# Two gated graph layers with a residual layer norm: statistics instructions in the norm, another gate order in the last row block

### What does this kernel compute?

```python
def _ggc(x, adj, W, wih, whh, bih, bhh):
    m = adj @ (x @ W)
    gi = m @ wih.T + bih
    gh = x @ whh.T + bhh
    i_r, i_z, i_n = jnp.split(gi, 3, axis=-1)
    h_r, h_z, h_n = jnp.split(gh, 3, axis=-1)
    r = jax.nn.sigmoid(i_r + h_r)
    z = jax.nn.sigmoid(i_z + h_z)
    n = jnp.tanh(i_n + r * h_n)
    return (1.0 - z) * n + z * x

h = relu(_ggc(x, adj, W1, ...))
y = x + relu(_ggc(h, adj, W2, ...))
out = (y - mean(y)) / sqrt(var(y) + 1e-5)
```

### What was edited?

The norm's mean and variance come from one `bn_stats` for each of the eight groups of 64 features of a partition and one `bn_aggr` for each; a small addition puts the epsilon on. The centring needs only the mean, and the sum of squares goes. In the last row block the gates are made in the order r, z, n instead of r, n, z. `LENGTH` and the needs of the steps change with it.

```diff
-              FLUSH=2.9, CLOSE=2.9, OPEN=1.4, SUM=1.4, PRE=1.5, MIX=1.45, NORM=1.4, VAR=0.9, LAST=4.6,
-              NEXT_X=0.8, KEEP_V=1.3, CENTER=2.5, ROOT=4.0, GATES=2.85, TURN=0.75)
+              FLUSH=2.9, CLOSE=2.9, OPEN=1.4, SUM=1.4, PRE=1.5, MIX=1.45, NORM=3.0, LAST=3.4,
+              NEXT_X=0.8, KEEP_V=1.3, CENTER=1.1, ROOT=4.0, GATES=2.85, TURN=0.75)
...
+        z_before_n = 0.95 if row is rows[-1] else 0.0
         add("SIG_R", row, (("GATES", i), -1.85), *one("PRE"), *one("SIG_R"))
-        add("PRE", row, (("GATES", i), -0.95), (("SIG_R", i),), *one("TANH"), *one("PRE"))
-        add("SIG_Z", row, (("GATES", i),), *one("MIX"), *one("SIG_Z"))
+        add("PRE", row, (("GATES", i), z_before_n - 0.95), (("SIG_R", i),), *one("TANH"), *one("PRE"))
+        add("SIG_Z", row, (("GATES", i), -z_before_n), *one("MIX"), *one("SIG_Z"))
...
             def norm(row):
...
-                dve.tensor_reduce(stats[:, n, 0, :], summed(row), AX.X, ALU.add).then_inc(mean_ready, 1)
-
-            def variance(row):
-                n = row.index - N1
-                if row is not rows[-1]:
-                    dve.wait_ge(squares_ready, n + 1)
-                then_next(dve.tensor_reduce(stats[:, n, 2, :], squared(row), AX.X, ALU.add))
-                dve.tensor_scalar(stats[:, n, 3, :], stats[:, n, 2, :], 1.0 / D, EPS, ALU.mult, ALU.add).then_inc(var_ready, 1)
+
+                for t in range(KT):
+                    ins = dve.bn_stats(moments[:, n % 2, t, :], summed(row)[:, t, :])
+                then_next(ins)
+                for t in range(KT):
+                    ins = dve.bn_aggr(stats[:, n, t, :], moments[:, n % 2, t, :])
+                ins.then_inc(mean_ready, 1)
+                dve.wait_ge(mean_ready, n + 1)
+                dve.tensor_scalar(root[:, n, :], stats[:, n, :, 1], EPS, None, ALU.add).then_inc(var_ready, 1)
 
             def scale_last(row):
                 n = row.index - N1
-                dve.wait_ge(mean_ready, n + 1)
-                then_next(dve.tensor_scalar(stats[:, n, 1, :], stats[:, n, 0, :], 1.0 / D, None, ALU.mult))
-                then_next(dve.tensor_tensor(summed(row), summed(row), spread(stats[:, n, 1, :]), ALU.subtract))
-                then_next(dve.tensor_tensor(squared(row), summed(row), summed(row), ALU.mult))
-                variance(row)
+                dve.tensor_tensor(summed(row), summed(row), spread(stats[:, n, :, 0]), ALU.subtract).then_inc(centered, 1)
+                dve.wait_ge(centered, n + 1)
                 dve.wait_ge(root_ready, n + 1)
-                dve.tensor_tensor(summed(row), summed(row), spread(stats[:, n, 0, :]), ALU.mult).then_inc(norm_ready, 1)
+                dve.tensor_tensor(summed(row), summed(row), spread(root[:, n, :]), ALU.mult).then_inc(norm_ready, 1)
...
             def center(row):
                 n = row.index - N1
                 pool.wait_ge(mean_ready, n + 1)
-                then_next(pool.tensor_scalar(stats[:, n, 1, :], stats[:, n, 0, :], 1.0 / D, None, ALU.mult))
-                then_next(pool.tensor_tensor(summed(row), summed(row), spread(stats[:, n, 1, :]), ALU.subtract))
-                pool.tensor_tensor(squared(row), summed(row), summed(row), ALU.mult).then_inc(squares_ready, 1)
+                pool.tensor_tensor(summed(row), summed(row), spread(stats[:, n, :, 0]), ALU.subtract).then_inc(centered, 1)
...
+                order = "rzn" if row is rows[-1] else "rnz"
+                for gate in order:
+                    if gate == "z" and turned[0] > N1:
+                        pe.wait_ge(h_taken, turned[0] - N1)
```

More of the change, by code:

```diff
@@ L49 @@
 LENGTH = dict(ODD=1.2, SAVE=1.3, V=1.3, SIG_R=0.7, SIG_Z=1.4, TANH=0.75, RELU=0.65, KEEP=0.65,
-              FLUSH=2.9, CLOSE=2.9, OPEN=1.4, SUM=1.4, PRE=1.5, MIX=1.45, NORM=1.4, VAR=0.9, LAST=4.6,
-              NEXT_X=0.8, KEEP_V=1.3, CENTER=2.5, ROOT=4.0, GATES=2.85, TURN=0.75)
+              FLUSH=2.9, CLOSE=2.9, OPEN=1.4, SUM=1.4, PRE=1.5, MIX=1.45, NORM=3.0, LAST=3.4,
+              NEXT_X=0.8, KEEP_V=1.3, CENTER=1.1, ROOT=4.0, GATES=2.85, TURN=0.75)
 ENGINE = dict(GATES="PE", TURN="PE", ODD="ACT", V="ACT", SIG_R="ACT", SIG_Z="ACT", TANH="ACT", RELU="ACT", KEEP="ACT",
               SAVE="DVE", FLUSH="DVE", CLOSE="DVE", OPEN="DVE", SUM="DVE", PRE="DVE", MIX="DVE", NORM="DVE",
-              VAR="DVE", LAST="DVE", NEXT_X="POOL", KEEP_V="POOL", CENTER="POOL", ROOT="POOL")
+              LAST="DVE", NEXT_X="POOL", KEEP_V="POOL", CENTER="POOL", ROOT="POOL")
 Unit = namedtuple("Unit", "n kind q row chunk part tiles halves load held run first last")
@@ L232, in order_steps @@
                 add("CENTER", row, (("NORM", i),), *one("CENTER"))
-                add("VAR", row, (("CENTER", i),), *one("VAR"))
-                add("ROOT", row, (("VAR", i),), *one("ROOT"))
+                add("ROOT", row, (("CENTER", i),), *one("ROOT"))
     for u in units:
@@ L358, in gated_graph_layers @@
         fresh = sb("fresh", [P, HALF])
-        stats = sb("stats", [P, NB, 4, KT])
+        moments = sb("moments", [P, 2, KT, 6])
+        stats = sb("stats", [P, NB, KT, 2])
+        root = sb("root", [P, NB, KT])
         minus_half = sb("minus_half", [P, KT])
@@ L404, in gated_graph_layers @@
         mean_ready = sem("mean_ready")
-        squares_ready = sem("squares_ready")
+        centered = sem("centered")
         var_ready = sem("var_ready")
@@ L440, in summed @@
             return part[:, row.q, :].rearrange("p (t d) -> p t d", d=D)
-        def squared(row):
-            return xr[:, row.q, :, :]
         def by_row(bank):
@@ L526, in sigmoid_z @@
             def sigmoid_z(row):
-                act.wait_ge(gates_ready, 3 * row.index + 3)
+                act.wait_ge(gates_ready, 3 * row.index + (2 if row is rows[-1] else 3))
                 if row.index:
@@ L671, in pre_tanh @@
             def pre_tanh(row):
-                dve.wait_ge(gates_ready, 3 * row.index + 2)
+                dve.wait_ge(gates_ready, 3 * row.index + (3 if row is rows[-1] else 2))
                 dve.wait_ge(r_ready, row.index + 1)
@@ L735, in _ @@
                     norm(what)
-                if step == "VAR":
-                    variance(what)
                 if step == "LAST":
@@ L782, in center, with take_root @@
                 pool.wait_ge(mean_ready, n + 1)
-                then_next(pool.tensor_scalar(stats[:, n, 1, :], stats[:, n, 0, :], 1.0 / D, None, ALU.mult))
-                then_next(pool.tensor_tensor(summed(row), summed(row), spread(stats[:, n, 1, :]), ALU.subtract))
-                pool.tensor_tensor(squared(row), summed(row), summed(row), ALU.mult).then_inc(squares_ready, 1)
-            def root(row):
+                pool.tensor_tensor(summed(row), summed(row), spread(stats[:, n, :, 0]), ALU.subtract).then_inc(centered, 1)
+            def take_root(row):
                 n = row.index - N1
                 pool.wait_ge(var_ready, n + 1)
-                pool.tensor_tensor(stats[:, n, 0, :], stats[:, n, 3, :], minus_half[:, :], ALU.pow).then_inc(root_ready, 1)
+                pool.tensor_tensor(root[:, n, :], root[:, n, :], minus_half[:, :], ALU.pow).then_inc(root_ready, 1)
             def scale(row):
                 n = row.index - N1
+                pool.wait_ge(centered, n + 1)
                 pool.wait_ge(root_ready, n + 1)
-                pool.tensor_tensor(summed(row), summed(row), spread(stats[:, n, 0, :]), ALU.mult).then_inc(norm_ready, 1)
+                pool.tensor_tensor(summed(row), summed(row), spread(root[:, n, :]), ALU.mult).then_inc(norm_ready, 1)
                 pool.wait_ge(norm_ready, n + 1)
@@ L806, in _ @@
                 if step == "ROOT":
-                    root(what)
+                    take_root(what)
                     scale(what)
                 if step == "LAST":
-                    root(what)
+                    take_root(what)
         @block.tensor
@@ L879, in gates @@
                     pe.wait_ge(z_less_ready, i)
[L880 to L891, removed]
+                order = "rzn" if row is rows[-1] else "rnz"
+                for gate in order:
+                    if gate == "z" and turned[0] > N1:
+                        pe.wait_ge(h_taken, turned[0] - N1)
+                    for h in row.halves:
+                        if gate == "r":
+                            done = pe.matmul(r_acc[own(h), :], weights[:, 0:D], g_in[:, cols(h)], start=True, stop=True)
+                        if gate == "z":
+                            done = pe.matmul(z_acc[own(h), :], weights[:, D:2 * D], g_in[:, cols(h)], start=True, stop=True)
+                        if gate == "n":
+                            pe.matmul(ni_acc[own(h), :], weights[0:D, 2 * D:3 * D], g_in[0:D, cols(h)], start=True, stop=True)
+                            done = pe.matmul(nh_acc[own(h), :], weights[D:P, 2 * D:3 * D], g_in[D:P, cols(h)],
+                                             start=True, stop=True)
+                    done.then_inc(gates_ready, 1)
```

### What did one profiled run look like?

One profiled execution on the slowest core, in us unless ns is written; L12 is line 12 of the kernel. 1 busy time (PEld: TensorE's weight loads), 2 busy tenths in 40 slices (PEclk: granted clock), 3 DMA queues, 4 the chain that ended last, 5 costly groups with the idle time before them and its releaser, 6 DMA issues.

```text
span 993.4 us, 10482 instructions
## 1 busy us (share of the span) xinstructions
PE 952.5 (96%) x4424; PEld 334.0 (34%) x4424; DVE 202.7 (20%) x298; ACT 79.7 (8%) x125; POOL 74.9 (8%) x86
## 2 busy tenths in 40 slices
PE   5689999999989999999999999999999999999994
PEld 1234434443433443333333333333333333333331
DVE  0013232212112102111111131012310121236366
ACT  1020020002002001000200010000110000212131
POOL 2000000000000000000000000000000000017345
PEclk9999999999999999999999999999999999999997
DMA  9999999999999999999969999999979999999980
GB/s 362 420 421 421 421 420 421 420 422 420 421 421 420 421 421 421 366 416 421 420 250 393 423 421 420 368 409 422 420 325 374 394 422 421 421 421 423 421 352 32
DMA packets 55757, 393.09 MB, mean 396 GB/s; under 512 B 6400, under 2 KB 6432, under 8 KB 8608
## 3 DMA queue, kind: packets, MB, share of 16 engines
q1 hardware_dynamic: 54288, 388.26, 94.8%
q0 software_dynamic: 1424, 4.17, 1.1%
HBM read 390.31 MB, written 2.10 MB: 395 GB/s over the span
## 4 chain that ended last, share of the span: by engine, by line
PE 63%; issue 29%; DMA 5%; POOL 2%; ACT 0%; DVE 0%; POOLq 0%; SPq 0%; DVEq 0%; ACTq 0%
PE shared_acc L853 32%; PE open_acc L853 15%; PE ni_acc L853 3%; PE nh_acc L853 3%; PE r_acc L853 3%; PE z_acc L853 3%; DMA ring<-adj_t 2%; DMA x_keep<-x_pack 2%; PE ni_acc L884 1%; PE z_acc L890 1%; PE r_acc L881 1%; POOL z_gate L773 1%; DMA bias<-biases 1%; PE z_acc L910 0%; PE ni_acc L910 0%
## 5 line engine op out<-in xcount | busy, mean ns | idle before, releaser
L853 PE MATMUL shared_acc<-ring,hr 128*64 128x512 f32 x968 | 382.0, 593 | 0.0
L853 PE MATMUL shared_acc<-ring,xr 128*64 128x512 f32 x776 | 338.5, 592 | 1.1 <-DMA ring<-adj_t 1.1
L853 PE MATMUL open_acc<-ring,xr 128*64 128x512 f32 x896 | 205.2, 598 | 18.5 <-DMA ring<-adj_t 18.5
L853 PEld LDWEIGHTS shared_acc<-ring,xr 128*64 128x64 f32 x776 | 105.7, 137 | 214.8 <-issue 214.2
L853 PEld LDWEIGHTS shared_acc<-ring,hr 128*64 128x64 f32 x968 | 119.3, 137 | 26.1 <-issue 25.7
L853 PEld LDWEIGHTS open_acc<-ring,xr 128*64 128x64 f32 x896 | 71.7, 137 | 141.6 <-issue 141.2
L773 POOL TENSOR_TENSOR z_gate<-z_gate,x_keep 128x512 f32<-128x512 f32 (+1 forms) x9 | 11.4, 1267 | 824.5 <-ACT z_gate L530 824.5
L523 ACT ACTIVATE r_gate<-r_acc,bias_sum 128x512 f32<-128x512 f32 (+1 forms) x17 | 11.7, 687 | 643.9 <-PE r_acc L881 643.9
L853 PE MATMUL open_acc<-held,xr 128*64 128x512 f32 x248 | 55.8, 594 | 4.6 <-DMA held<-adj_t 4.6
L853 PE MATMUL open_acc<-ring,hr 128*64 128x512 f32 x256 | 57.1, 593 | 0.0
L853 PE MATMUL r_acc<-ring,hr 128*64 128x512 f32 x168 | 51.8, 592 | 0.0
(11 more groups left out here) (100 smaller groups left out, 575.6 us busy)
## 6 DMA issues: line engine op xcount, KB each, us to landing
ring<-adj_t SPq DMA_DIRECT2D x337, 1024.0 KB, 16.8
held<-adj_t SPq DMA_DIRECT2D x31, 1024.0 KB, 16.4
xr<-x_rows SPq DMA_DIRECT2D x8, 256.0 KB, 17.8
x_keep<-x_pack POOLq DMA_DIRECT2D x8, 256.0 KB, 6.7
out<-part POOLq DMA_DIRECT2D x7, 256.0 KB, 6.4
out<-part SPq DMA_DIRECT2D x1, 256.0 KB, 2.0
part<-wih_t POOLq DMA_DIRECT2D x2, 48.0 KB, 5.9
w_gate<-whh_t POOLq DMA_DIRECT2D x2, 48.0 KB, 6.2
```

The costliest lines, as they stand in the source:

```text
L853: done = pe.matmul(pairs[pair][h][own(to), :], (hr if by_h else xr)[:, u.chunk, j, :], tile_of(u, t, h), start=(u.n, at) in sum_begins, st ...
```

### How fast was the old version?

| | before |
|---|---|
| median of 3 executions | 993.72 us (993.35 to 994.35) |
| the profiled execution, its own time | 995.16 us |
| its span in the profile | 993.4 us |
| TensorE (PE) busy | 952.5 us, 96% of the span |
| VectorE (DVE) busy | 202.7 us, 20%, 298 instructions |
| ScalarE (ACT) busy | 79.7 us, 8% |
| GpSimd (POOL) busy | 74.9 us, 8%, 86 instructions |
| mean granted TensorE clock | 0.993 |
| memory traffic over the span | 395 GB/s |

### What happened to the run time?

Run time stayed within half a per cent, up by 0.47%.

The changed kernel took 998.96 us (median of 6 executions, 997.81 to 999.66), the kernel before 993.68 us in the same comparison: a ratio of 1.0047, with a 95% interval of 1.0036 to 1.0057. By the ratio it is slower by some 4.7 us. The profiled execution took 999.45 us, its span is 997.7 us against 993.4.

The account below looks back on a forecast made before the run. TensorE, gapless until about 972 us, was taken as the bound, leaving unabsorbed delays and the tail: 0.4 us for gates plus 0.3 to 1.0 for the mix, nothing in the tail, about 0.6 over 993.7, so 994.3 us (992.6 to 995.7).

Parts of the forecast that it names:

- TensorE has no gap until about 972 us: Whole kernel: TensorE runs gapless until about 972 us, so only delays it cannot absorb and the 20 us tail count.
- The last closing sum moves by 0.3 to 1 us: Before the tail: longer VectorE norms delay the mix before the last closing sum by 0.3 us, 1 if the addition is held up.
- some 2 us more work on VectorE for each row block: Row blocks before the last: VectorE gets some 2 us more work each, so normalisation ends 1 to 2 us later.
- The small addition of epsilon is held up beside GpSimd's centring: Before the last closing sum: the addition may be held up, as at 0.96 us before, making the mix's delay 1 us.
- The statistics take 0.23 and 0.17 us each, 3.2 us in all, so the tail gains nothing: Last row block: eight bn_stats and eight bn_aggr, 3.2 us plus a 0.17 us addition, against 3.27 us before; no gain.
- The gates in the order r, z, n cost 0.4 us: Last row block: n comes at about 979.8 instead of 978.2 us, delaying pre-tanh sum, tanh and mix; about 0.4 us.
- The other side, 992.6 us, if the statistics overlap: Tail: overlapping bn instructions take some 0.1 us each, statistics 1.8 us, closing sum spared; 992.6 us, no separate chance given.

### Why was the prediction wrong?

The main cause: the change altered the order in which the engines do their steps, the prediction took that order as it was, and the new order costs 4.4 us. (Row blocks are numbered from 0 to 16 in the order in which they are closed; 16 is the last.) The new table says 1.1 us for GpSimd's centring instead of 2.5, and the variance step between centring and root is gone. The order is built by a greedy rule that gives a free engine whatever is ready first. With these lengths the root, scaling and store of a finished row block (4.0 us in the table, and on nobody's path there) are ready a little ahead of GpSimd's product of z and the old state for the next mix, and go first. Because the product is then late, the rule puts the mix of row block 14 behind the closing sum of block 15 on VectorE, and the turn of block 14 into rows behind the gates of block 15 on TensorE. From there the norm of block 14, the mix of block 15 and the last closing sum form a queue on VectorE, which stands idle in it for 1.89 us until that turn comes, and the last closing sum begins 13.5 us behind that of block 15 instead of 10.6, at 975.53 us instead of 972.15. With only that one length set back to 2.5, and every instruction of the change left as it is, the old order returns and the kernel takes 994.06 us against 994.19 for the kernel before: a ratio of 1.0003 where the change has 1.0047. The order is thus worth 4.4 us of the 4.7. What else the change did, dearer last gates and cheaper statistics, nearly cancels.

Step by step:

- *TensorE has no gap until about 972 us, so only the tail and the waits into it count.* Right, apart from waits for loads early on, which both kernels have. After the change TensorE runs without a new gap up to 972.5 us and the whole difference lies behind that.
- *The last closing sum moves by 0.3 to 1 us, since VectorE's norm is longer.* This is the step that failed: it moved by 3.4 us, 2.95 of it in that queue. The term had the wrong cause too: it was worked out on the old order, and in that order, with the one length set back, the longer norm did not move the last closing sum at all (10.58 us behind that of block 15, as before). Nor was there some 2 us more work on VectorE for each row block: the statistics and the addition took 1.11, 0.64 and 0.17 us where the two sums and the addition had taken 0.69, 0.68 and 0.17, or 0.96 where the addition was held up; VectorE's busy time grew by 2.1 us in the whole kernel. The later start costs a second time, for which the prediction had no term: between its last products and the last gates TensorE did only the 0.75 us of a turn in 5.9 us, before in 3.0, and made these gates at a mean granted clock of 0.54 instead of 0.64, in 5.37 us instead of 4.69. With the one length set back the same 16 matmuls took 4.46 us at 0.66, so some 0.9 of the 4.4 us came through the clock; these are one execution of each kernel.
- *The small addition of epsilon is held up beside GpSimd's centring.* It was not, 0.17 us every time. The 0.96 us that the prediction read in the kernel before stood beside GpSimd's product of z and not beside the centring. What was held up by the centring is the mix: its first half took 1.56 us instead of 0.69.
- *The statistics take 0.23 and 0.17 us each, 3.2 us in all, so the tail gains nothing.* The overlap of instructions is what failed here: the single durations were near, 0.21 and 0.15 us, but eight in a row overlap: 1.11 us for eight `bn_stats` and 0.64 us for eight `bn_aggr`. From the first reduction to the end of the variance the tail went from 3.27 to 1.99 us. The root gave 0.36 us of it back (2.03 us beside the centring on VectorE, 1.67 before). The new statistics alone, in the old order and with the old gates, took 993.19 us against 994.19, a ratio of 0.9990 (0.9980 to 1.0000): they gain about 1 us, at the edge of the noise.
- *The gates in the order r, z, n cost 0.4 us.* The direction was right, the size probably too small: by the ratios 1.3 us in both places where it was tried (1.0003 against 0.9990 in the old order of steps, 1.0047 against 1.0034 in the changed one), by the medians 0.9 us in the old order; in each pair the intervals still overlap. In the old order of steps 0.35 us is what the prediction saw, the later pre-tanh sum; 0.7 us more comes from the second half of the mix, which now ran beside GpSimd's scaling of the block before and took 1.41 us instead of 0.69.
- *The other side, 992.6 us, if the statistics overlap.* The mechanism came true, the time did not: that gain was there, and the order and the gates took back more than it gave.

Not settled: how much the changed orders of VectorE, TensorE and GpSimd cost apart; ScalarE's did not change, and VectorE's and TensorE's were never run without each other. With GpSimd's changed order alone the kernel took 996.77 us (ratio 1.0026, 1.0011 to 1.0041); with GpSimd's put right for that one block and those of VectorE and TensorE left as changed it took 998.09 us (1.0040, 1.0026 to 1.0055). The orders of VectorE and TensorE together are enough to lose nearly all. GpSimd's lost about half, with an interval from a quarter to nearly the whole; the last closing sum, about 1 us later in its profiled execution, explains only a part.

### What carries over to other kernels?

Where a table of assumed lengths decides the order of the work, a diff to the table is a diff to the program: build the order with both tables and compare, before any instruction is costed. A truer length can give a worse order, since a greedy rule fills a free engine with work that nobody waits for just before work that somebody does. Cost a run of small independent instructions by the length of the run, not by one instruction times their number.

### What did the runs show of the hardware that was not expected?

Small independent VectorE instructions overlap, as the prediction had weighed only as the strongest way to another outcome. In the groups of the kernel after (busy time, mean ns of one):

```profile
L700 DVE BATCH_NORM_STATS2 moments<-part 128x6 f32<-128x64 f32 x64 | 8.9, 213 | 0.3
L703 DVE BATCH_NORM_AGGREGATE stats<-moments 128x2 f32<-128x6 f32 x64 | 5.1, 154 | 0.3
```

A `bn_stats` on 128 x 64 shows 0.21 us in the trace, yet eight took 1.11 us together, 0.14 us each; a `bn_aggr` shows 0.15 us, and eight took 0.64 us, 0.08 us each.

A VectorE instruction with both inputs in SBUF was stretched by a GpSimd instruction on 128 x 512 that ran at the same time: halves of the mix took 1.56 and 1.39 us in the kernel after, and 1.41 us in the one with the centring's length put back, instead of 0.69. The Trainium skill, "SBUF — State Buffer", section "Who interferes with whom", says that a VectorE instruction with two SBUF inputs contends with a GpSimd instruction that reads SBUF. The trace agrees: the first half of the mix that took 1.56 us began 0.04 us after the start of the 1.05 us centring and took 0.87 us longer than alone. Beside GpSimd's root, on only 128 x 8, a half of the mix kept its 0.69 us (974.92 us in the kernel after). The first instruction of the pre-tanh sum, which reads one of its operands from PSUM, kept its 0.75 us beside GpSimd's square of the kernel before:

```profile
967.36 1.04 POOL L785 TENSOR_TENSOR xr<-part 128x512 f32<-128x512 f32 x1
967.73 0.75 DVE L677 SCALAR_TENSOR_TENSOR work<-nh_acc,bias,r_gate 128x512 f32<-128x512 f32 x1 [1.90 <-PE nh_acc L885]
```

Two SBUF inputs are not the only way to be held up: the small addition of the kernel before, on 128 x 8 with a single SBUF input, took 0.96 us instead of 0.17 beside GpSimd's product of z.
